# One attention and mixture-of-experts layer on one core: first pair of batches by batch, one score store, the last pair's end in halves, first normalisation's small steps on GpSimd

## The diff under test

For the first pair alone, projection, rotation, split and spreading go batch by batch, in operations of 256 columns instead of 512; the second batch's spreading has semaphores of its own and goes out after the first's. The first split of x comes ahead of that of the weights, and its low part moves from GpSimd to VectorE. The filling matmuls around the bias product go from 18 to 2 + 7. The scores of a chunk are stored by one transfer instead of 16, at an earlier beat, and the four loads for the first pair follow one another at an earlier beat. In the last pair the sums of the last two experts are made by TensorE in the accumulator with the transpose, and the second normalisation and the store go in two halves. In the first normalisation the addition of epsilon and the shift move from VectorE to GpSimd, where they stand around the root; the shift is made by one operation per tile. All beats are multiplied by ten, and a few are moved.

```diff
-FRAME = 288
+FRAME = 2880
...
-    take_max=(69, 92, 112, 162, 194, 261, 263, 274, 306, 316, 322, 333), normalise=890, residual1=992, shift1=1067,
...
 WARM_FIRST = 13
-WARM_MAXIMA = 18
+WARM_BIAS = 2
+WARM_MAXIMA = 7
...
-    save_scores=991, turn_scores=567, routing_exp=106, copy_scores=587, routing=(40, 100, 113, 116, 126, 137, 162,
+    save_scores=6017, turn_scores=5670, routing_exp=1060, copy_scores=5870, routing=(400, 1000, 1130, 1160, 1260,
...
+SUMMED = EXPERTS - 2
...
-    load_scores=(-471, -438, -403, -292), store=1090,
+    load_scores=(-5980, -5970, -5960, -5950), store=10900,
...
+            def expand_first(b):
+                if b == 0:
+                    sp.wait_ge(low_ready, 2)
+                    sp.wait_ge(spread_cleared[0], 2)
+                else:
+                    sp.wait_ge(low_second, 2)
+                for k in range(12):
+                    if k not in FIRST_BY_ACT:
+                        dst, src = block_rows(0, k, batch_cols(b))
+                        sp.dma_start(dst, src).then_inc((spread_second if b else spread_set[0])[k // 6], 16)
...
-                tiles = (hi - lo) * TILES
+
                 dst = score_rows[:, lo * SEQ:hi * SEQ].rearrange("e (t q) -> t e q", q=P)
-                for t in range(tiles):
-                    sp.dma_start(dst[t], scoreT[t * EXPERTS:(t + 1) * EXPERTS, c, :]).then_inc(score_saved, 16)
+                sp.dma_start(dst, scoreT[:, c, :]).then_inc(score_saved, 16)
...
@@ -490,6 +515,12 @@
                 sp.dma_start(score_all[:, rows, :], src.partition_broadcast(P)).then_inc(score_loaded[k], 16)
 
             def store(p):
+                if p == PAIRS - 1:
+                    for half in range(2):
+                        sp.wait_ge(out_ready, p * 2 * TILES + (half + 1) * TILES)
+                        dst = out[2 * p + half].rearrange("(t p) d -> p t d", p=P)
+                        sp.dma_start(dst, out_tok[:, p % 2, half * TILES:(half + 1) * TILES]).then_inc(stored[p % 2], 16)
+                    return
                 sp.wait_ge(out_ready, (p + 1) * 2 * TILES)
...
@@ -547,19 +581,28 @@
                 pe.matmul(dst, w_low, rows_high, start=False, stop=False)
                 return pe.matmul(dst, w_high, rows_low, start=False, stop=stop)
 
-            def warm(count):
+            def warm(count, bank):
 
                 for _ in range(count):
-                    pe.matmul(ps_pv[:, 0, :], blank[:], blank[:].unsqueeze(1).to_broadcast([P, 4, P]),
+                    pe.matmul(bank[:, 0, :], blank[:], blank[:].unsqueeze(1).to_broadcast([P, 4, P]),
                               start=True, stop=True)
 
             def project(p, k):
                 i = p % 2
                 bank, full = fill("project", p, k)
                 if k == 0:
-                    pe.wait_ge(x_low_ready, p + 1)
                     if p == 0:
                         pe.wait_ge(wqkv_ready, 1)
+                    pe.wait_ge(x_low_ready, p + 1)
+                if p == 0:
+
+                    b, w = k // 2, k % 2
+                    for t in range(2):
+                        cols = slice((2 * w + t) * D, (2 * w + t + 1) * D)
+                        last = products(bank[:, batch_cols(t)], wqkv_high[:, cols], wqkv_low[:, cols],
+                                        xT_high[:, i, batch_cols(b)], xT_low[:, i, batch_cols(b)], True, True)
+                    last.then_inc(full, 1)
+                    return
                 cols = slice(k * D, (k + 1) * D)
                 products(bank, wqkv_high[:, cols], wqkv_low[:, cols], xT_high[:, i, :], xT_low[:, i, :],
...
                     if s == 0:
+                        warm(WARM_BIAS, ps_score)
                         pe.wait_ge(setup_act, 1)
                         pe.wait_ge(setup_dve, 1)
                         pe.matmul(ps_pv[:, 0, 0:D], bv_all, wo_sb[:], start=True, stop=True).then_inc(bo_full, 1)
+                        warm(WARM_MAXIMA, ps_score)
                         pe.wait_ge(bo_ready, 1)
-                        warm(WARM_MAXIMA)
                     if m in (0, 2) and n % 2 == 0:
                         pe.wait_ge(spread_set[n // 2 % 2][m // 2], 6 * 16 * (n // 4 + 1))
+                    if m in (0, 2) and n == 1:
+                        pe.wait_ge(spread_second[m // 2], 6 * 16)
                     if s < len(WARM_STEPS):
-                        warm(WARM_STEPS[s])
+                        warm(WARM_STEPS[s], ps_pv)
                     for half in range(2):
                         bank, before = max_bank(s, half)
                         if before:
...
 
+            def turn_last():
+
+                p = PAIRS - 1
+                pe.matmul(ps_pv[:, 0, :], blank[:], blank[:].unsqueeze(1).to_broadcast([P, 4, P]), start=True, stop=False,
+                          skip_group_check=True)
+                for e in range(SUMMED - 1, EXPERTS):
+                    if e < SUMMED:
+                        pe.wait_ge(y_added, p * EXPERTS + SUMMED)
+                        rows = z2T[:, p % 2, :]
+                    else:
+                        pe.wait_ge(y_scaled_ready, p * EXPERTS + e + 1)
+                        rows = y_scaled[:, e % 2, :]
+                    for t in range(2 * TILES):
+                        last = pe.matmul(ps_pv[:, 0, t * P:(t + 1) * P], rows[:, t * P:(t + 1) * P], ident_sb[:],
+                                         start=False, stop=(e == EXPERTS - 1), skip_group_check=True)
+                last.then_inc(emit_full, 1)
+
...
+            def high_first(b):
+                for w in range(2):
+                    act.wait_ge(rot_ready, 2 * b + w + 1)
+                    act.activation(parts[:, 1 + w, batch_cols(b)], rot[:, w, batch_cols(b)], ACT.Copy).then_inc(high_ready, 1)
...
+            def expand_first(b, half):
+                if b == 0:
+                    act.wait_ge(low_ready, 2)
+                    act.wait_ge(spread_cleared[0], 2)
+                else:
+                    act.wait_ge(low_second, 2)
                 for k in FIRST_BY_ACT:
-                    dst, src = block_rows(0, k)
-                    act.dma_start(dst, src).then_inc(spread_set[0][k // 6], 16)
+                    if k // 6 == half:
+                        dst, src = block_rows(0, k, batch_cols(b))
+                        act.dma_start(dst, src).then_inc((spread_second if b else spread_set[0])[half], 16)
...
+            split_x(0)
...
-                dve.wait_ge(stats_step, n * 4 + 4)
-                dve.tensor_scalar(var1[:, c, :], mv1[:, c, :, 1], EPS, None, ALU.add).then_inc(var_ready, 1)
-
-            def shift(n):
-                dve.wait_ge(rstd1_ready, n + 1)
-                c = n % 2
-                dve.scalar_tensor_tensor(out=shift1[:, c, :], in0=mv1[:, c, :, 0], scalar=-1.0, in1=rstd1[:, c, :],
-                                         op0=ALU.mult, op1=ALU.mult).then_inc(shift1_ready, 1)
...
-                for t in range(2 * TILES):
-                    dve.wait_ge(ln2_step, p * 4 * TILES + t + 1)
-                    dve.bn_aggr(mv2[:, t, :], stats2[:, t, :]).then_inc(ln2_step, 1)
-                dve.wait_ge(ln2_step, (p + 1) * 4 * TILES)
-                dve.tensor_scalar(var2[:], mv2[:, :, 1], EPS, None, ALU.add).then_inc(var2_ready, 1)
+                halves = ((0, TILES), (TILES, 2 * TILES)) if p == PAIRS - 1 else ((0, 2 * TILES),)
+                for lo, hi in halves:
+                    for t in range(lo, hi):
+                        dve.bn_stats(stats2[:, t, :], ps_pv[:, 0, t * P:(t + 1) * P]).then_inc(ln2_step, 1)
+                    for t in range(lo, hi):
+                        dve.wait_ge(ln2_step, p * 4 * TILES + lo + t + 1)
+                        dve.bn_aggr(mv2[:, t, :], stats2[:, t, :]).then_inc(ln2_step, 1)
+                    dve.wait_ge(ln2_step, p * 4 * TILES + 2 * hi)
+                    dve.tensor_scalar(var2[:, lo:hi], mv2[:, lo:hi, 1], EPS, None, ALU.add).then_inc(var2_ready, 1)
...
+                    if p == PAIRS - 1 and t == TILES:
+                        dve.wait_ge(rstd2_ready, PAIRS + 1)
...
+            def term_first(b, w):
+                filled(dve, "project", 0, 2 * b + w)
+                bank = bank_of("project", 0, 2 * b + w)
+                for i in range(2):
+                    last = dve.scalar_tensor_tensor(
+                        out=terms[:, w, i, batch_cols(b)], in0=ps_pass[:, bank, batch_cols(i)],
+                        scalar=b4_sb[:, 2 * w + i:2 * w + i + 1], in1=rope_sb[:, i, :], op0=ALU.add, op1=ALU.mult)
+                last.then_inc(pass_read[bank], 1)
+                emptied(dve, "project", 0, 2 * b + w)
+                dve.tensor_tensor(rot[:, w, batch_cols(b)], terms[:, w, 0, batch_cols(b)], terms[:, w, 1, batch_cols(b)],
+                                  ALU.add).then_inc(rot_ready, 1)
 
             def low_first():
                 for w in range(2):
                     dve.wait_ge(high_ready, w + 1)
```

(146 more changed lines are left out.)

49 lines of the change are left out of this document (14 added, 35 removed).

## The program it belongs to

```python
# x: (16, 256, 128) float32; 16 heads of 8; 8 experts, hidden 256, top 2
q, k, v = x @ wq + bq, x @ wk + bk, x @ wv + bv        # per head; rope on q and k
p = softmax(q @ k.T / sqrt(8) + causal_mask)
x = layernorm(x + (p @ v) @ wo + bo)                   # no scale or bias, eps 1e-5
probs = softmax(x @ Wg)
top, index = top_k(probs, 2); top = top / sum(top)
y = sum over the two experts e of top_e * (relu(x @ W1[e] + b1[e]) @ W2[e] + b2[e])
out = layernorm(x + y)
```

## Where the time went without the edit

| what | value |
|---|---|
| time, median of 3 runs | 475.6 us (475.13 to 479.58) |
| profiled execution: own time, span | 476.17 us, 473.7 us |
| busy: TensorE, VectorE, ScalarE, GpSimd | 431.3, 367.9, 311.5, 240.5 us |
| TensorE and VectorE busy in 25 us, 85 to 110 us | 24.35, 22.75 us |
| TensorE busy in 20 us, 230 to 250 us; granted clock | 12.70 us; 0.83 |
| granted clock from 15 to 25 us | 0.69 |
| VectorE's first product of the rotation begins | 8.39 us |
| last product of the last expert begins | 463.63 us |

### Its profile

How to read it: one execution, slowest core, us unless ns; L and a number is a source line. 1 busy time by engine, 2 the same in 40 slices (tenths; PEclk the granted TensorE clock), 3 DMA queues, 4 the chain that set the end, 5 groups by cost and what they waited for, 6 DMA issues and landing times.

```text
span 473.7 us, 9673 instructions
## 1 busy us (share of the span) xinstructions
PE 431.3 (91%) x3579; PEld 292.4 (62%) x3579; DVE 367.9 (78%) x741; ACT 311.5 (66%) x505; POOL 240.5 (51%) x241
## 2 busy tenths in 40 slices
PE   7898999999999998998758998799999999999992
PEld 3354556655656665565435665577878788888881
DVE  6286789999898999977724467687888888879794
ACT  3114566776666676566537875588888888888780
POOL 5352666757576674655415434134454545454554
PEclk9799999999999999999979999799999999999997
DMA  4616233151712414032350011253182828252700
GB/s 118 145 36 206 63 91 93 26 135 58 208 31 60 123 25 113 25 87 77 96 88 4 1 53 36 43 112 96 47 163 58 157 57 152 56 152 64 143 22 22
DMA packets 30206, 39.63 MB, mean 84 GB/s; under 512 B 3792, under 2 KB 14032, under 8 KB 30160
## 3 DMA queue, kind: packets, MB, share of 16 engines
q1 hardware_dynamic: 29680, 38.24, 34.3%
q10 hardware_dynamic: 480, 0.79, 0.7%
HBM read 23.94 MB, written 2.23 MB: 55 GB/s over the span
## 4 chain that ended last, share of the span: by engine, by line
PE 65%; DVE 15%; ACT 6%; DMA 4%; issue 4%; SPq 3%; POOL 2%; POOLq 0%; DVEq 0%; ACTq 0%
PE ps_max L623 7%; PE ps_pv L677 6%; DVE row_max L998 5%; PE ps_score L546 5%; PE ps_score L548 5%; PE ps_score L547 5%; PE ps_max L546 5%; PE ps_max L603 4%; PE ps_max L548 4%; PE ps_max L547 4%; ACT probs L853 4%; PE ps_pass L546 3%; PE ps_pass L543 3%; PE ps_pass L548 3%; PE ps_pass L547 3%
## 5 line engine op out<-in xcount | busy, mean ns | idle before, releaser
L998 DVE TENSOR_REDUCE row_max<-ps_max 128x2 f32<-128x512 f32 (+1 forms) x192 | 126.5, 684 | 42.8 <-PE ps_max L623 42.5
L853 ACT ACTIVATE probs<-ps_score 128x1024 f32<-128x1024 f32 x96 | 98.1, 1022 | 61.0 <-PE ps_score L643 61.0
L1260 POOL TENSOR_SCALAR_AFFINE_SELECT probs<-probs 128x512 f32<-128x512 f32 (+1 forms) x96 | 75.9, 791 | 94.7 <-ACT probs L853 94.7
L1278 POOL TENSOR_TENSOR parts<-parts 128x512 f32<-128x512 f32 x56 | 72.4, 1293 | 70.9 <-DVE parts L1136 69.9
L1123 DVE TENSOR_TENSOR spread<-ps_max,spread 128x512 fp32r<-128x512 f32 x89 | 60.0, 684 | 21.5 <-ACT spread L926 21.5
L917 ACT ACTIVATE ps_max<-ps_max,b_sb 128x512 f32<-128x512 f32 x89 | 58.9, 663 | 16.8 <-PE ps_max L548 15.3
L623 PE MATMUL ps_max<-spread 31*128 31x128 f32 (+1 forms) x512 | 53.8, 308 | 7.9 <-DMA spread<-neg_max 6.5
L603 PE MATMUL ps_max<-mask_bf,ident_bf 128*128 128x256 bf16 (+1 forms) x192 | 51.7, 314 | 7.3 <-DVE row_max L998 5.7
L677 PE MATMUL ps_pv<-probs,v_aug 128*32 128x256 f32 (+1 forms) x1024 | 52.4, 336 | 3.3 <-POOL probs L1260 3.0
L643 PE MATMUL ps_score<-spread 32*128 32x256 f32 (+1 forms) x512 | 53.8, 308 | 1.5 <-ACT probs L853 0.9
L926 ACT ACTIVATE spread<-ps_max 128x512 fp32r<-128x512 f32 x89 | 52.5, 599 | 3.5 <-PE ps_score L548 1.1
(11 more groups left out here) (129 smaller groups left out, 816.3 us busy)
## 6 DMA issues: line engine op xcount, KB each, us to landing
early<-score_rows SPq DMA_DIRECT2D x32, 512.0 KB, 6.0
spread<-parts SPq DMA_DIRECT2D x90, 128.0 KB, 2.8
early<-in_xT SPq DMA_DIRECT2D x8, 256.0 KB, 3.0
x_bo<-in_x SPq DMA_DIRECT2D x8, 256.0 KB, 3.5
out<-probs SPq DMA_DIRECT2D x8, 256.0 KB, 2.4
spread<-neg_max SPq DMA_DIRECT2D x64, 4.0 KB
x1T<-in_w SPq DMA_DIRECT2D x1, 1024.0 KB, 6.5
spread<-parts ACTq DMA_DIRECT2D x6, 128.0 KB, 4.3
```

The costliest lines, as they stand in the source:

```text
L853: act.activation(probs[:, n % 2, m * 2 * BANK:(m + 1) * 2 * BANK], ps_score[:].rearrange("p a b -> p (a b)"), ACT.Exp, scale=SCALE).then_i ...
L998: dve.tensor_reduce(out=dst, in_=ps_max[:, bank, :].rearrange("p (g q) -> p g q", q=q), axis=AXIS.X, op=ALU.max).then_inc(max_read[bank], 1)
L1260: pool.affine_select(out=part, in_=part, compare_op=ALU.is_ge, fill=0.0, base=0, pattern=[[0, 4 if wide else 8], [1, P]], channel_multipli ...
L1278: pool.tensor_tensor(z2T[:, p % 2, :], before, y_scaled[:, n % 2, :], ALU.add).then_inc(y_added, 1)
```

## Expected

The prediction took TensorE to bound the kernel through most of attention, so only its time without useful work could be saved: start 5, score loads 4, end 2, together 11 us, giving 464.5 us, range 460 to 470.

## Measured

The kernel now needs 2.9% less time.

The changed kernel takes 462.91 us (median of 4 runs, 460.44 to 466.05), the kernel before 476.92 us (median of 4 runs, 475.13 to 479.58). The ratio is 0.9705, with a 95% interval of 0.9623 to 0.9788. The span of the profiled execution falls from 473.7 to 458.7 us, by 15.0 us.

What follows compares the result with a forecast made beforehand.

Steps and rivals of the forecast that it cites:

- the start: Ahead of the first maxima: spreading issued near 11.4 us instead of 14.13, fillers ending near 18 us instead of 23.0; 5 us saved.
- the score loads: Late in attention, maxima queue behind three 512 KB loads; one earlier store and earlier loads save 4 of about 5.5 us.
- the first normalisation: In each batch, VectorE loses a 1.23 us shift and a short addition; on a stage bound by TensorE, nothing counted.
- the end: Last pair: two additions leave GpSimd's chain, about 1.5 us; with halved normalising overlapping the root, together 2 us.
- the strongest way to a slower time: GpSimd's new operations cost 3.7 us per batch, 1 us showing in 16 batches, score loads save nothing: about 485 us; slower 0.04.
- the forecast's remaining half a microsecond: At the end, halves overlap the root and half of 1.37 us normalising goes behind it; with 1.5 us for additions, 2 us.

## Looking back

### Why the prediction was right

The measured 462.91 us lies in the range of 460 to 470, and the gain is 14.0 us where 11 were forecast. The two large terms had the right mechanism: the start came out at its size, the score loads 1.2 us above it. The two small ones were mis-sized: the first normalisation brought about 3 us where nothing was forecast, and the end 0.85 us less than forecast. That the total still lies in the range is in part luck: a term of some 3 us was missing, and the range was wide enough to hold it.

**The main cause: two stretches in which TensorE waited for transfers became 5.2 us shorter each, 10.4 of the 15.0 us by which the spans differ.** At the start, the forecast said that spreading the first batch before the second would move TensorE's first maxima from 23 to 18 us. They began at 17.60 us instead of 22.84. That the shorter row of fillers did not do it by itself was shown by running the kernel before with 7 fillers instead of 18 ahead of the maxima: TensorE then stood still for 2.58 us until the transfers had landed, at 21.80 us and 7.58 us behind their first issue, and the time ratio was 1.0029 (0.9983 to 1.0076). In the changed kernel the first issue comes 3.0 us earlier, and the halved transfers have landed 6.05 us behind it at the latest, so at least 1.5 us more are a sooner landing. The shorter row was probably needed too, as the row of 20 took 7.03 us before, but no run has the long row with the earlier transfers. No run separates what makes the issue earlier, the operations on one batch at a time or the split of x ahead of that of the weights.

**The score traffic was right in its mechanism.** In the kernel before, 16 stores occupied SyncE's queue for 5.71 us; three loads of 512 KB followed, and the small transfers of the negated maxima right behind them. The landing in the chain of waits, and TensorE's matmul behind it in the timeline, before and after:

```profile
235.37 6.34 DMA spread<-neg_max
...
241.76 0.58 PE L623 MATMUL ps_max<-spread 31*128 31x256 f32 x2 [5.52 <-DMA spread<-neg_max]
```

```profile
229.07 2.69 DMA spread<-neg_max
...
231.80 0.39 PE L669 MATMUL ps_max<-spread 31*128 31x256 f32 x2 [0.75 <-DMA spread<-neg_max]
```

The maxima landed 6.34 us after their last issue before and 2.69 us after it now, and TensorE waited 0.75 us for them instead of 5.52. The two batches around it took 28.77 us instead of 33.93: 5.2 us, where 4 were forecast. Of these 4.7 are idle time; the rest is TensorE's busy time, 24.47 us instead of 24.92, in a stretch where the granted clock averaged 0.94 instead of 0.90. With the old score traffic put back into the changed kernel the two batches took 33.29 us. The Trainium skill, "DMA: Bandwidth & Descriptors", section "Queues, rings and completion order", states that a transfer's completion is signalled only after every earlier write of the same DMA engine; the trace agrees as far as it goes, since 16 KB of maxima needed 6.34 us behind the loads; whether their data or only the signal waited, it doesn't show.

**The single store brings this gain, and the earlier beats are not shown to add to it.** The forecast named both and did not part them. With one store at the old beats the two batches took 29.16 us, and TensorE waited for no landing of the maxima: 4.1 of the 4.5 us that the old traffic costs come from replacing 16 issues (6.05 us with the old traffic put back) by one (0.60 us). The remaining 0.4 us are less than what the clock makes out: in the second of the two batches TensorE was busy 12.78 us at a granted clock of 0.88 with the old beats, and 11.57 us at 1.00 with the new.

**The term of the first normalisation was mis-sized: 0 forecast, 2.5 to 3.4 measured.** The step was that a stage bound by TensorE gains nothing when VectorE is relieved. It holds for most of attention, where the batches kept their spacing of 13.25 and 14.6 us. It fails in two places. Where VectorE also routes the first eight batches it is the engine that bounds: busy 14.08 of 14.83 us before, 13.01 of 13.85 after. And behind the last maxima TensorE waits for VectorE's results and for the last normalisation. With nothing but this move in the kernel before, the first place went from 14.83 to 13.86 us, the second from 51.45 to 49.05 us, and the whole ratio was 0.9948 (0.9906 to 0.999), 2.5 us; the two places alone are 3.4. The second place is the looser one: it took 50.58 us in another execution with the normalisation as before, and with the move put back in the changed kernel it lost 1.53 us. Its 2.4 us are in part TensorE's clock: TensorE was busy 43.55 us there at a granted clock of 0.93, and 42.79 us at 0.95 with the move.

What VectorE lost was hardly work but waiting for GpSimd. The timeline of the kernel before, one operation of GpSimd and one of VectorE at each of three moments:

```profile
177.16 1.27 POOL L1231 TENSOR_TENSOR xT_low<-early,xT_high 128x512 fp32r<-128x512 f32 x1
177.23 1.23 DVE L1031 TENSOR_SCALAR var<-mv 128x2 f32<-128x2 f32 x1
...
271.44 1.28 POOL L1278 TENSOR_TENSOR parts<-x1T,parts 128x512 f32<-128x512 f32 x1
271.50 1.23 DVE L1036 SCALAR_TENSOR_TENSOR shift<-mv,rstd 128x2 f32<-128x2 f32 x1 [0.81 <-POOL rstd L1268]
...
295.29 1.26 POOL L1278 TENSOR_TENSOR parts<-parts 128x512 f32<-128x512 f32 x1
295.35 1.22 DVE L1036 SCALAR_TENSOR_TENSOR shift<-mv,rstd 128x2 f32<-128x2 f32 x1 [0.16 <-POOL rstd L1268]
```

Each operation of VectorE on 2 columns ends with the GpSimd operation that began just ahead of it. Undisturbed, the shift takes 0.153 us (the median of its 16) and the addition 0.169 (likewise). Twelve of the 32 in this trace take 1.16 to 1.23 us, and all twelve end within 0.03 us of GpSimd's operation. The Trainium skill, "SBUF — State Buffer", section "Who interferes with whom", states that the two engines share one pair of ports as an exclusive lock and, of VectorE's two-port modes, that whoever issues first gets the pair for the whole instruction while the other is blocked; the trace agrees in all twelve, though it doesn't show the mode. Nine of them lie where the batches kept their spacing to 0.2 us; one lies in the first place and two lie in the second. Behind these two TensorE waits 0.55 and 3.35 us before; with the move alone the trace shows no wait at the one and 2.81 us at the other. No run took away the holds and left the steps on VectorE. The forecast took a held shift of 1.23 us for what each batch pays. It also feared 1.23 us for each of GpSimd's new operations: they took 0.23 us for the addition and 0.27 for each shift, so the strongest way to a slower time had no ground.

**The end was mis-sized: 2 forecast, 1.15 measured.** The forecast gave about 1.5 us to making the last two sums on TensorE. From the last product's start to the first statistics it took 3.40 us before and 3.35 after: nothing gained. Twelve float32 products with the identity replace four transposes, appear as 24 matmuls and take 2.84 us, and the first of them stands in TensorE's order behind the last expert product. What the forecast left out of its sum are these products: it priced the additions that leave GpSimd, and not the matmuls that take their place. The halves of the normalisation and of the store did better than the forecast's remaining half a microsecond: from the first statistics to the end of the span it took 473.7 - 467.03 = 6.7 us before and 458.7 - 453.13 = 5.6 us after, 1.1 us less.

**The sum.** By the times at which the batches' maxima are issued in the two traces: 5.25 at the start, 1.1 at the routing (11th to 14th batch), 5.2 at the score loads, 2.4 behind the last maxima and 1.15 at the end are 15.1 us, and the spans differ by 15.0 us; 0.4 us lost between the first two stores and 0.3 us gained between the 1st and the 11th batch nearly cancel. The spans are those of the two profiled executions; between the medians it is 14.0 us.

### What to carry to other kernels

A stage that is bound by one engine on the average has places where another bounds it: look at the batch that carries extra work and at the part where the stages overlap before an engine's relief is put at zero. A tiny operation with a duration eight times its median may be waiting inside itself, as the twelve did here; compare the largest with the median, and see which other engine's instruction ends at the same moment. In a queue of transfers, what stands ahead of a small urgent one is its price: replacing 16 issues by one was worth more here than moving them.

### What the runs showed of the hardware

TensorE's granted clock fell to its lower level of 1.2 GHz for some 6 us in five of the six executions profiled behind the result, beside the third, the ninth or the thirteenth batch. In the two kernels compared it did not fall there; it fell where TensorE had waited, as at the score loads: to 0.50 from 240 to 246 us before and to between 0.56 and 0.59 from 214 to 218 us after. Stretches of 2 us (stretch, its length; busy time and instructions of TensorE's matmuls, TensorE's weight loads, VectorE, ScalarE and GpSimd; granted clock, DMA share, GB/s), of the run with the last sums on GpSimd and of the changed kernel at the same place of the same batch:

```profile
138.00:140.00 2.00, 1.76 (x18) 0.95 (x17) 1.67 (x4) 1.61 (x3) 2.00 (x3) 1.00 0.01 4
140.00:142.00 2.00, 1.71 (x13) 1.30 (x14) 1.47 (x3) 1.42 (x3) 1.07 (x2) 0.69 0.51 108
142.00:144.00 2.00, 2.00 (x11) 2.00 (x11) 1.52 (x6) 0.90 (x2) 1.56 (x2) 0.50 0.10 32
```

```profile
138.86:140.86 2.00, 1.75 (x18) 0.94 (x17) 1.66 (x4) 1.61 (x3) 2.00 (x3) 1.00 0.01 4
140.86:142.86 2.00, 1.71 (x18) 1.39 (x18) 1.67 (x4) 1.59 (x3) 1.07 (x2) 1.00 0.50 110
142.86:144.86 2.00, 2.00 (x34) 1.64 (x36) 1.47 (x6) 0.73 (x2) 1.72 (x2) 1.00 0.09 30
```

TensorE was busy for 1.76 and 1.75 of 2 us ahead of this place, at the seam between two batches; behind it the clock went to 0.50 in one and stayed at 1.00 in the other, and where it had fallen it stood at 1.00 again after 6 us of full work. The batch with the fall took 16.35 us from maxima to maxima, the other 13.25; in the other four runs such a batch took 16.21 to 16.41 us. It is 3 us, as much as the smaller terms of this study. It came in two runs of the kernel before with one part altered and in three of the changed kernel, so no part of the change accounts for it; what decides whether the clock falls at such a seam stays open. The parts were therefore sized by stretches of the traces and not by the totals of single runs.
